# Attention of 64 graphs: values as the stationary operand on four column parts of the array, transposed probabilities streaming

## The edit

The two operands of unit V are swapped: the values of a head (32 columns, without the ones) are loaded as weights, and the transposed probabilities (128 columns) stream. The four graphs write partitions 0-31, 32-63, 64-95 and 96-127 of `bank_o`, so each uses another part of 32 columns of the array. A bank now holds four heads, transposed. A new unit O, three times a group, copies the bank to SBUF on ScalarE, transposes it back into `bank_o` with four transposes on TensorE, and scales it on VectorE. The row sums come from the exponentials, as the accumulator output of the ScalarE instruction. The residual is added in three pieces rather than four, and its statistics are taken in three pieces rather than two. The copy and the scaled result share a slot of `stage`. The list of units is in a new order.

```diff
-EH = H // GB
 L = 2
-VW = HD + 1
...
+        (0, ("I", "xn")), (1, ("I", "xT")), (0, ("Q", 0)), (0, ("S", 0)), (0, ("S", 1)), (-1, ("N", 1, 0)),
+        (-1, ("N", 1, 1)), (0, ("L", 4)), (0, ("Q", 1)), (0, ("S", 2)), (0, ("L", 5)), (0, ("T", 0)), (0, ("S", 3)),
+        (0, ("Q", 2)), (-1, ("N", 1, 2)), (0, ("L", 6)), (0, ("L", 7)), (0, ("T", 1)), (0, ("S", 4)),
...
-        v = sb("v", [P, GB, H, VW])
+        v = sb("v", [P, GB, H, HD])
         pr = sb("pr", [P, 3, GB, N])
         nmax = sb("nmax", [P, 3, GB])
         prT = sb("prT", [P, 2, GB, N])
-        rden = sb("rden", [P, 2, H])
-        att = sb("att", [P, GB, EH * HD])
-        st0 = sb("st0", [P, GB, 2, 6])
+        rsum = sb("rsum", [P, DC, GB, HPC])
+        rden = sb("rden", [P, 2, GB * HPC])
+        st0 = sb("st0", [P, GB, DC, 6])
...
+        oT = stage[:, NT - 1, 0, :].bitcast(F32)
+        att = oT
...
-                elif u[0] == "V" and u[1] % EH == EH - 1:
-
-                    e = u[1] // EH
-                    eng.wait_ge(att_ok, g * GB + e + 1)
+                elif u[0] == "O":
+
+                    c = u[1]
+                    eng.wait_ge(att_ok, g * DC + c + 1)
                     eng.wait_ge(ld_xn, (g + 1) * 16)
-                    cols = slice(e * EH * HD, (e + 1) * EH * HD)
-                    eng.tensor_tensor(xn[:, :, cols], xn[:, :, cols], att[:, :, :], ALU.add).then_inc(res0_ok, 1)
+                    cols = slice(c * P, (c + 1) * P)
+                    eng.tensor_tensor(xn[:, :, cols], xn[:, :, cols], att.rearrange("p (b e) -> p b e", b=GB),
+                                      ALU.add).then_inc(res0_ok, 1)
...
+                    if i == NT - 1:
+                        if some(n := g * DC):
+                            eng.wait_ge(res0_ok, n)
...
+                    c, j = divmod(q, HPC)
                     eng.wait_ge(nmax_ok, g * NQ + q + 1)
                     for b in range(GB):
                         last = eng.activation(pr[:, q % 3, b, :], pr[:, q % 3, b, :], ACT.Exp,
-                                              bias=nmax[:, q % 3, b:b + 1])
+                                              bias=nmax[:, q % 3, b:b + 1], accum_out=rsum[:, c, b, j:j + 1])
                     last.then_inc(exp_ok, 1)
...
+                elif u[0] == "O":
+
+                    c = u[1]
+                    eng.wait_ge(o_mm, g * NQ + HPC * (c + 1))
+                    if c == 0:
+                        eng.wait_ge(st_qk[NT - 1], (g + 1) * (32 * 2))
+                    else:
+                        eng.wait_ge(res0_ok, g * DC + c)
+                    eng.activation(oT, bank_o[:, :], ACT.Copy).then_inc(oT_ok, 1)
...
-                elif u[0] == "V":
-                    q = u[1]
-                    e = q // EH
-                    if q % EH == EH - 1:
-
-                        o = bank_o[:, 0:H * VW].rearrange("p (h d) -> p h d", h=H)
-                        eng.wait_ge(o_mm, g * NQ + q + 1)
-                        eng.reciprocal(rden[:, e % 2, :], o[:, :, HD]).then_inc(rden_ok, 1)
-                        eng.wait_ge(rden_ok, g * GB + e + 1)
-                        if some(n := g * GB + e):
-                            eng.wait_ge(res0_ok, n)
-                        eng.tensor_tensor(att[:, :, :].rearrange("p b (h d) -> p (b h) d", h=EH), o[:, :, 0:HD],
-                                          rden[:, e % 2, :].unsqueeze(2).to_broadcast([P, H, HD]),
-                                          ALU.mult).then_inc(att_ok, 1)
-                    if q == 2 * EH + 1:
-                        stats0(g, 0)
+                elif u[0] == "O":
+
+                    c = u[1]
+                    eng.wait_ge(exp_ok, g * NQ + HPC * (c + 1))
+                    eng.reciprocal(rden[:, c % 2, :], rsum[:, c, :, :].rearrange("p b j -> p (b j)")).then_inc(rden_ok, 1)
+                    eng.wait_ge(rden_ok, g * DC + c + 1)
+                    eng.wait_ge(on_mm, g * DC + c + 1)
+                    eng.tensor_tensor(att.rearrange("p (h d) -> p h d", d=HD),
+                                      bank_o[:, :].rearrange("p (h d) -> p h d", d=HD),
+                                      rden[:, c % 2, :].unsqueeze(2).to_broadcast([P, GB * HPC, HD]),
+                                      ALU.mult).then_inc(att_ok, 1)
+                    if c > 0:
+                        stats0(g, c - 1)
...
-                    stats0(g, 1)
-                    eng.wait_ge(st0_ok, (g + 1) * 2)
+                    stats0(g, DC - 1)
+                    eng.wait_ge(st0_ok, (g + 1) * DC)
...
-            def stats0(g, e):
-
-                eng.wait_ge(res0_ok, g * GB + 2 * e + 2)
+            def stats0(g, c):
+
+                eng.wait_ge(res0_ok, g * DC + c + 1)
                 for b in range(GB):
-                    last = eng.bn_stats(st0[:, b, e, :], xn[:, b, e * (D // 2):(e + 1) * (D // 2)])
+                    last = eng.bn_stats(st0[:, b, c, :], xn[:, b, c * P:(c + 1) * P])
                 last.then_inc(st0_ok, 1)
...
-                    e, hh = divmod(q, EH)
+                    c, j = divmod(q, HPC)
                     eng.wait_ge(pt_sb, g * NQ + q + 1)
                     if q == 0:
                         eng.wait_ge(v_sb, (g + 1) * GB)
-                    if hh == 0:
-                        if some(n := g * GB + e):
+                    if j == 0:
+                        if some(n := g * DC + c):
                             eng.wait_ge(att_ok, n)
                     for b in range(GB):
-                        cols = slice((b * EH + hh) * VW, (b * EH + hh + 1) * VW)
-                        last = eng.matmul(bank_o[:, cols], prT[:, q % 2, b, :], v[:, b, q, :], start=True, stop=True)
+                        last = eng.matmul(bank_o[b * HD:(b + 1) * HD, j * N:(j + 1) * N], v[:, b, q, :],
+                                          prT[:, q % 2, b, :], start=True, stop=True)
                     last.then_inc(o_mm, 1)
+                elif u[0] == "O":
+
+                    c = u[1]
+                    eng.wait_ge(oT_ok, g * DC + c + 1)
+                    for j in range(HPC):
+                        last = eng.transpose(
+                            bank_o[:, :].rearrange("p (b h d) -> p h b d", b=GB, h=HPC)[:, j],
+                            oT[:, j * N:(j + 1) * N], ident[:, :])
+                    last.then_inc(on_mm, 1)
                 elif u[0] == "D":
                     c = u[1]
                     if c == 0:
                         eng.wait_ge(pt_sb, (g + 1) * NQ)
                     elif c == 1:
-                        eng.wait_ge(att_ok, (g + 1) * GB)
+                        eng.wait_ge(att_ok, (g + 1) * DC)
```

More of the change, by code:

```diff
@@ L199, in graph_blocks @@
         o_mm = sem("o_mm")
+        oT_ok = sem("oT_ok")
+        on_mm = sem("on_mm")
         rden_ok = sem("rden_ok")
@@ L420, in _ @@
             eng.memset(half[:, 1, :], 0.5).then_inc(const_done, 1)
-            eng.memset(v[:, :, :, HD:VW], 1.0).then_inc(const_done, 1)
             eng.memset(hl[:, :, D:D + 1], 1.0).then_inc(const_done, 1)
@@ L483, in sd @@
                 eng.tensor_tensor(sc[:, 1, :], sc[:, 0, :], half[:, 1, :], ALU.pow).then_inc(sd_ok, 1)
-            eng.wait_ge(const_done, 5)
+            eng.wait_ge(const_done, 4)
             over_turns(eng, unit)
```

## The computation

```python
NB, N, D, H = 64, 128, 384, 12          # graphs, nodes, features, heads of width HD = 32
def _L0_gnn_ref(input_graph, adj, Wq, bq, Wk, bk, Wv, bv, beta):
    q, k, v = (split_heads(input_graph @ W + b) ...)
    scores = jnp.einsum('bhqd,bhkd->bhqk', q, k) / jnp.sqrt(jnp.asarray(HD, input_graph.dtype))
    scores = scores + beta * adj_e
    scores = jnp.where(adj_e > 0, scores, jnp.asarray(-9000000000000000.0, scores.dtype))
    probs = jax.nn.softmax(scores, axis=-1)
    out = jnp.einsum('bhqk,bhkd->bhqd', probs, v)
    return out.transpose(0, 2, 1, 3).reshape(...)

def _L1_gnn_ref(hidden_state, adjacency_matrix, W_left, W_right, W_lin, b_lin, ln_a, ln_b):
    for l in range(2):
        # two products h W, two products h m^T masked by the triangles of adj, exp, normalise,
        # times (h W_lin + b_lin), layer norm, relu
        ...

x = _layernorm(x + _L0_gnn_ref(x, adj, ...), axis=-1)
x = _layernorm(x + _L1_gnn_ref(x, adj, ...), axis=-1)
```

## Where the time went without the edit

| | value |
|---|---|
| time, median of 3 runs | 1635.42 us |
| the profiled execution's own time | 1636.96 us |
| its span in the profile | 1635.2 us |
| TensorE matmul (PE) busy | 1558.1 us, 95% |
| TensorE weight load (PEld) busy | 1374.0 us, 84% |
| VectorE (DVE) busy | 1167.9 us, 71% |
| ScalarE (ACT) busy | 693.0 us, 42% |
| GpSimd (POOL) busy | 298.5 us, 18% |
| mean granted TensorE clock | 0.971 |
| DMA, mean busy share of the queue | 48.0% |

### Its profile

How to read it: one execution, slowest core, us unless ns; L and a number is a source line. 1 busy time by engine, 2 the same in 40 slices (tenths; PEclk the granted TensorE clock), 3 DMA queues, 4 the chain that set the end, 5 groups by cost and what they waited for, 6 DMA issues and landing times.

```text
span 1635.2 us, 29257 instructions
## 1 busy us (share of the span) xinstructions
PE 1558.1 (95%) x9184; PEld 1374.0 (84%) x9184; DVE 1167.9 (71%) x2444; ACT 693.0 (42%) x1585; POOL 298.5 (18%) x272
## 2 busy tenths in 40 slices
PE   6899999999999999999999999999999999999874
PEld 5788889888888988888898888989888898888763
DVE  4646876868687686867768687686868768686755
ACT  1525435253453535445263544526344352534421
POOL 1411212112121211212111121211212121121110
PEclk9589999999999999999999999999999999999987
DMA  9635362645536355453635645354564626455110
GB/s 324 210 135 215 137 235 95 232 160 180 192 137 226 118 205 192 160 212 122 224 117 201 215 157 214 113 209 141 180 221 141 227 99 232 152 180 193 52 59 20
DMA packets 119498, 279.29 MB, mean 171 GB/s; under 512 B 8880, under 2 KB 21168, under 8 KB 119472
## 3 DMA queue, kind: packets, MB, share of 16 engines
q1 hardware_dynamic: 119472, 278.96, 48.0%
HBM read 153.10 MB, written 125.83 MB: 171 GB/s over the span
## 4 chain that ended last, share of the span: by engine, by line
PE 68%; issue 18%; POOL 6%; DVE 4%; DMA 3%; ACT 1%; SPq 0%; POOLq 0%; DVEq 0%; ACTq 0%
PE bank_p L793 28%; PE bank_o L863 10%; PE bank_o L793 6%; PE bank_t L850 5%; PE bank_s L841 4%; POOL hT_lo L469 4%; PE bank_c L922 4%; PE bank_s L793 3%; PE bank_u L922 3%; PE bank_c L933 2%; PE bank_p L933 2%; DMA adjT<-adjT_in 1%; POOL sc L483 1%; DVE st L693 1%; DVE xn L652 1%
## 5 line engine op out<-in xcount | busy, mean ns | idle before, releaser
L515 ACT ACTIVATE pr<-pr,nmax 128x128 f32<-128x128 f32 x768 | 244.8, 392 | 114.1 <-DVE nmax L620 112.3
L663 DVE TENSOR_TENSOR nT_lo<-bank_p,nT_hi 128x512 fp32r<-128x512 f32 x144 | 99.0, 687 | 162.0 <-ACT nT_hi L538 160.9
L793 PE MATMUL bank_p<-hT_hi,w_hi 128*128 128x512 f32 x432 | 180.7, 418 | 24.3 <-POOL hT_lo L469 22.9
L863 PE MATMUL bank_o<-v,prT 128*128 128x33 f32 x1536 | 200.2, 278 | 0.2
L863 PEld LDWEIGHTS bank_o<-v,prT 128*128 128x128 f32 x1536 | 197.5, 200 | 1.0 <-issue 1.0
L538 ACT ACTIVATE nT_hi<-bank_p 128x512 fp32r<-128x512 f32 x144 | 85.8, 596 | 214.2 <-PE bank_p L793 213.5
L793 PE MATMUL bank_p<-hT_hi,w_lo 128*128 128x512 f32 x432 | 172.0, 398 | 0.0
L793 PE MATMUL bank_p<-hT_lo,w_hi 128*128 128x512 f32 x432 | 171.9, 398 | 0.0
L447 POOL TENSOR_TENSOR xn<-xn,att 128x384 f32<-128x384 f32 x64 | 64.6, 1010 | 576.1 <-DVE att L633 576.1
L615 DVE SCALAR_TENSOR_TENSOR pr<-bank_s,bias 128x512 f32<-128x512 f32 x192 | 131.1, 683 | 47.1 <-PE bank_s L841 31.5
L523 ACT ACTIVATE prT<-bank_t 128x512 f32<-128x512 f32 x192 | 113.5, 591 | 72.9 <-PE bank_t L850 70.1
(11 more groups left out here) (145 smaller groups left out, 3661.2 us busy)
## 6 DMA issues: line engine op xcount, KB each, us to landing
qk_scr<-stage SPq DMA_DIRECT2D x192, 512.0 KB, 3.9
qk<-qk_scr SPq DMA_DIRECT2D x192, 512.0 KB, 4.6
cs<-xT_in SPq DMA_DIRECT2D x16, 768.0 KB, 4.9
xn<-xn_in SPq DMA_DIRECT2D x16, 768.0 KB, 6.1
out_dram<-xn SPq DMA_DIRECT2D x16, 768.0 KB, 4.8
pr<-out_dram SPq DMA_DIRECT2D x16, 768.0 KB, 4.3
out_dram<-cs SPq DMA_DIRECT2D x16, 768.0 KB, 3.9
adj<-adj_in SPq DMA_DIRECT2D x16, 256.0 KB, 2.7
```

The lines of the kernel that those rows point to most:

```text
L515: last = eng.activation(pr[:, q % 3, b, :], pr[:, q % 3, b, :], ACT.Exp, bias=nmax[:, q % 3, b:b + 1])
L663: eng.tensor_tensor(nT_lo[:, m % 2, side, :], nh_bank(l, k)[:, :], nT_hi[:, m % 2, side, :].bitcast(F32), ALU.subtract).then_inc(n_lo_ok, 1)
L793: last = eng.matmul(out, a(c), b(c), start=(c == 0 and n == 0), stop=(c == DC - 1 and n == 2))
L863: last = eng.matmul(bank_o[:, cols], prT[:, q % 2, b, :], v[:, b, q, :], start=True, stop=True)
```

## Measured

Run time went down by 3.7%.

The kernel after took 1575.04 us, the median of 4 runs (1573.89 to 1577.63), beside 1636.14 us for the kernel before: a ratio of 0.963, 95% interval 0.9613 to 0.9647, 61 us or 3.7% faster. The prediction was 1619 us, so the time is inside its range, near the lower end, and the gain is 61 us where 16 or 17 were forecast.

The account below looks back on a forecast made before the run. TensorE was taken to bound the attention: 2.5 us saved a group less 1.3 for transposes left 1.2, 19 over 16 groups; less 0.2 a group for waits, 1619 us from the kernel before's 1636.14, range 1570 to 1665.

Parts of the forecast that it names:

- TensorE is the limit: In the attention of one group TensorE is busy 42.00 of 42.00 us, so its gains or losses reach the end.
- Eight instructions in a row would win nothing: Values times probabilities: 128 streamed columns cost 0.108 us, eight instructions 0.86 us a head against 0.81 before, without overlap.
- Five steps for eight, 0.60 us a head: Values times probabilities: only neighbouring graphs' instructions overlap, giving 0.54 us plus 0.06 for the array change, against 0.81.
- full overlap: All four column parts of the array work at once in values times probabilities; would give the range's lower end, 1570 us.
- an expected saving of 2.5 us a group: Values times probabilities of twelve heads: 12 x 0.81 less 12 x 0.60 us saved on TensorE in each group.
- guessed 0.06 for the whole: Change between full and divided array in a head's values times probabilities: a guessed 0.06 us.
- Twelve transposes back take 1.3 us: Twelve new TensorE transposes a group, at 0.44 us for four, take back 1.3 us of the saving.
- The sums on ScalarE stay off the path: Attention: sums of 48 exponentials add 0.1 to 0.19 us each; with copies ScalarE reaches 34 to 38 us, below TensorE.
- The 0.2 us a group: Attention: a deduction of 0.2 us a group from the gain for waits on the exponentials.
- The other side: Array parts do not overlap: each group pays 12 x 0.05 + 1.3 us and about 0.5 of waits, 1673 us; slower 0.32.

## Afterwards

### Why the prediction was right in direction and wrong in size

**The main cause.** The kernel became 61 us faster because the four graphs' products of a head now run at the same time on four 32-column parts of the array. A head's eight instructions came from 0.81 us to 0.35 in the chain of waits, though each lasts as long as before (278 and 288 ns), and the whole group covers 79.8 us instead of 200.2. With the same swap, the same weight loads of 32 columns and the same copies and transposes, but all four graphs of a head on one part, the kernel took 1677.94 us, slower than before; on two parts 1606.63; on four 1575.04. A head took 0.99, 0.56 and 0.35 us in them. The cause is shown, and its size: 103 us between one part and four.

**TensorE is the limit** in the attention: right. The prediction read 42.00 busy of 42.00 us; after the change it was 41.42 of 42, and the turn shrank from 96.55 to 92.78 us, some 3.2 of these 3.77 us by less work of TensorE.

**Eight instructions in a row would win nothing**, the prediction said from 0.108 us for 128 columns: right. With all graphs on one part they took 0.99 us a head, and that kernel was 44 us slower than before. That it was the load of 128 weight columns that set the pace before is not shown, since no run loads few columns and streams few.

**Five steps for eight, 0.60 us a head**: this is the step that failed. The prediction supposed that the two instructions of one product block the next graph's, so that only neighbours overlap. The measured time is two steps: a second head beside the first adds 0.22 us, which is 2 x 0.109 with four instructions in each. With two parts, used in turn, it is four steps (0.56 us), where the prediction's model made two parts equal to four. The order of the instructions matters too: with all eight of one part listed ahead of all eight of another, the two heads took 1.46 us, where eight on one part take 0.99. So full overlap is shown for instructions that go to the parts in turn, and not for blocks. The prediction had named full overlap, but only as what would give the lower end of its range, 1570 us; that is what came.

That turned an expected saving of 2.5 us a group into about 4.6. Before, the twelve heads are 10.1 us of the chain (the prediction took 12 x 0.81 = 9.7). After, eleven are 3.9 and the twelfth, hidden in a wait, is another 0.35 or so. Going back to the full array costs ten times 0.12 (four transposes behind a V took 0.47 us before and take 0.59 now), 1.2 us.

The Trainium skill, page "TensorEngine Tiling (Array Packing)", section "Theoretical Speedup", gives up to four times for a dimension of 32; this case's trace agrees, 8 x 0.109 = 0.87 us against 0.22 for the second of two heads. The same page, "Key Properties", says that a change of tiling mode drains the array. The trace doesn't show a drain as such, but a price at both changes: 0.13 us ahead of the first head and 0.15 more for the four transposes behind it (0.59 and 0.44). The prediction had guessed 0.06 for the whole.

**Twelve transposes back take 1.3 us**: right in the trace (0.44 for four, three times a group). 4.6 - 1.3 = 3.3 us a group is what the pieces of the chain give, for 3.2 less busy in the profile. But their price is not their length. With nine of twelve left out the turn became only 0.29 us shorter, where 0.98 us of transposes went: TensorE's idle time rose from 0.87 to 1.46 us a turn.

**The sums on ScalarE stay off the path**: right. At 0.191 us a read they were at the upper end of the estimate of 0.1 to 0.19, but ScalarE's busy time in the attention was 32.4 us, not 34 to 38, since a read overlaps with the next exponential. The estimate itself didn't follow from its rows: 392 ns for 128 columns and 591 for 512 leave a fixed part of 0.33 us and not one below 0.19 (if the two operations can be compared at all), so that it came close is luck. Without the sums the kernel took 1575.31 us, the same. The 0.2 us a group that the prediction took off for waits on the exponentials didn't come: TensorE's idle time fell by 0.55 us a turn.

**What the prediction left out** is the new order of the units, of which it said nothing. It is not a gain that could be had alone: in the kernel before it took 1717.52 us. There, with three heads a bank, each V behind a full bank waited for VectorE (47.5 us), and in every second turn the granted clock fell behind such a wait (0.72 over 6 us). Nor can the swap do without it: with the old order the kernel after took 1684.87 us, with 40.2 us of waits for the copy ahead of the transposes back, 17.2 for the scaling, and 22.0 for GpSimd's split `hT_lo`, a wait of 22.9 us before that the new order cuts to 3.9. So the 61 us don't divide into a share of each. The order is what lets TensorE turn its saved work into time, and 0.55 us a turn (9 us in all) of the gain is less waiting than before.

**The other side**, no overlap at all, was given as 1673 us. The kernel in which the graphs of a head could not overlap took 1677.94. So the total came close, but partly by luck. The prediction made it of 1.9 us more work for TensorE and 0.5 of waits a group. Measured, a turn of 99.50 us for 96.55, TensorE was busy 3.9 us a turn longer than before and idle 0.9 us less (0.51 for 1.42), so the work was twice as dear as supposed and the waits had the wrong sign.

**Ahead of the first turn** lie 6.1 us of gain, 2.3 more than one turn's 3.77. There the profiled execution of the kernel before had a granted clock of 0.60 from 24 to 92 us, and that of the kernel after 0.77. That difference could account for the 2.3 us, but no run separates it. Whether the change made it or the single execution is open, as four other variants of the kernel after had 0.65 to 0.84 there.

### What to carry to other kernels

If a product's result has 32 columns or fewer on one side, make that side the stationary one and send independent products to different 32-column parts: list them so that they go to the parts in turn, count steps by the fullest part, and add the change between divided and full array (here 0.13 us on the way in and 0.15 on the way back) for each place in the list, so that such products should stand together. Without the overlap the swap loses. When an engine at 95% gets less to do, lay the order out anew and test it, because here the old order turned a gain of 61 us into a loss of 50; and judge further savings on that engine by leaving the work out, since 0.98 us of it bought 0.29.

### What the runs showed of the hardware

- Fp32 products, each of them two instructions, overlap fully on four 32-column parts that are used in turn: 0.22 us for eight instructions that need 0.87 one behind the other. In blocks of eight on one part and eight on another they overlap only in part (1.46 us, where one such block takes 0.99).
- Going over to 32-column parts took 0.13 us, and going back 0.15 (four transposes in 0.59 us behind a V, 0.44 behind other work).
- A weight load of 32 columns shows 106 to 110 ns, one of 128 columns 192. Eight instructions in a row take 0.10 to 0.11 us each both with 128 columns loaded and 33 streaming and with 32 loaded and 128 streaming.
- The accumulator output of a ScalarE exponential is an instruction of its own, 191 ns in its row, that cost ScalarE 66.7 us for 768, 87 ns each, because it overlaps with the next.
- The granted clock was full (1.00, the level of 2.4 GHz) in the steady turns of both kernels, so that nothing of the difference between them there is the clock's. In the opening it was not (0.60 and 0.77 from 24 to 92 us), and in the kernel before with the new order it fell to 0.72 over 6 us behind a wait of TensorE of 2.3 us, in every second turn.
